# Sparse attention stage of an audio tower: key and weight columns spread by zero-stride matmul operands, exponentials read from PSUM, scan in single banks

**Trace summary.** The page is one execution under the profiler, slowest core; times in us unless marked ns, Lnnn a source line. Parts: engine busy times, 40 slices in busy tenths (PEclk is TensorE's granted clock), DMA queues, the critical chain, the costliest instruction groups (busy, mean ns, idle before and its releaser), DMA issues.

```text
span 6191.2 us, 70112 instructions
## 1 busy us (share of the span) xinstructions
PE 4537.7 (73%) x26128; PEld 2094.2 (34%) x26240; DVE 3566.3 (58%) x9069; ACT 2168.1 (35%) x3823; POOL 658.7 (11%) x698
## 2 busy tenths in 40 slices
PE   1867777778777687676786767867778677885777
PEld 0233332333323333233332333332333333333343
DVE  5655556555566555665556555656456555565655
ACT  1524235232442334332343323424234242352423
POOL 4200021000300003000030000300003000030000
PEclk9968788778887788877897868978789787896878
DMA  4000000000000000000000000000000000000000
GB/s 83 1 0 1 1 8 1 1 1 1 8 1 1 1 1 8 1 1 1 1 8 1 1 1 1 8 1 1 1 1 8 0 1 1 1 8 0 1 1 2
DMA packets 51320, 25.25 MB, mean 4 GB/s; under 512 B 45451, under 2 KB 49803, under 8 KB 50827
## 3 DMA queue, kind: packets, MB, share of 16 engines
q1 hardware_dynamic: 50955, 20.44, 1.6%
HBM read 16.02 MB, written 4.42 MB: 3 GB/s over the span
## 4 chain that ended last, share of the span: by engine, by line
PE 66%; DVE 23%; ACT 5%; issue 4%; DMA 1%; POOL 1%; SPq 0%; DVEq 0%
PE pair L629 8%; PE pair L601 7%; PE heads_bank L652 7%; PE pair L443 4%; PE pair L442 4%; PE pair L444 4%; PE pair L536 3%; DVE mc_t L1543 3%; PE heads_bank L851 2%; PE pair L889 2%; PE pair L730 2%; PE heads_bank L971 2%; PE pair L770 2%; PE turned_bank L629 2%; PE heads_bank L853 1%
## 5 line engine op out<-in xcount | busy, mean ns | idle before, releaser
L1543 DVE TENSOR_REDUCE mc_t<-pair 128x1 f32<-128x512 f32 (+3 forms) x1552 | 954.1, 658 | 365.6 <-PE pair L601 242.2
L1037 ACT ACTIVATE prob_t<-pair 128x512 f32<-128x512 f32 (+3 forms) x1528 | 800.0, 574 | 725.9 <-PE pair L629 396.3
L601 PE MATMUL pair<-arena 32*128 32x512 f32 (+3 forms) x3104 | 1003.8, 657 | 15.4 <-DVE prod L1900 14.6
L629 PE MATMUL pair<-q_t,arena 32*128 32x512 f32 (+3 forms) x3056 | 943.5, 619 | 0.0
L1247 POOL TENSOR_TENSOR stat<-stat,minus_half 128x4 f32<-128x4 f32 x208 | 220.6, 1063 | 5280.8 <-DVE stat L1488 5179.8
L536 PE MATMUL pair<-identb,arena 128*128 128x128 bf16 x1728 | 207.1, 308 | 667.9 <-ACT arena L1018 647.4
L652 PE MATMUL heads_bank<-prob_t,arena 128*9 128x512 f32 (+4 forms) x3584 | 455.3, 580 | 22.4 <-ACT prob_t L1037 16.8
L1682 DVE TENSOR_TENSOR arena<-arena,pair 128x1024 f32<-128x1024 f32 (+1 forms) x304 | 348.0, 1188 | 196.7 <-PE pair L770 195.4
L443 PE MATMUL pair<-xt,w_ab 128*128 128x512 bf16 (+2 forms) x1040 | 432.4, 416 | 15.3 <-issue 14.4
L444 PE MATMUL pair<-xt,w_ca 128*128 128x512 bf16 (+1 forms) x1016 | 418.5, 412 | 0.0
L1018 ACT ACTIVATE arena<-arena 128x512 bf16<-128x512 bf16 x144 | 90.7, 630 | 913.1 <-DVE arena L1501 913.1
(11 more groups left out here) (341 smaller groups left out, 7524.0 us busy)
## 6 DMA issues: line engine op xcount, KB each, us to landing
ahead<-in_x SPq DMA_DIRECT2D x18, 384.0 KB, 3.6
prob_t<-in_split SPq DMA_DIRECT2D x6, 512.0 KB, 3.5
skew<-prob_t SPq DMA_DIRECT2D x1, 2264.0 KB, 26.4
whole<-in_whole SPq DMA_DIRECT2D x1, 2099.0 KB, 7.8
out<-rows SPq DMA_DIRECT2D x16, 128.0 KB, 2.0
scan_t<-skew SPq DMA_DIRECT2D x1, 1224.0 KB, 6.5
rope<-in_whole SPq DMA_DIRECT2D x8, 64.0 KB, 2.8
prob_t<-in_split SPq DMA_DIRECT2D x16, 32.0 KB, 2.2
```

The lines of the kernel that those rows point to most:

```text
L601: mm = pe.matmul(ps[:, 0:cols], q[strip(h), it * P:(it + 1) * P], k[strip(h), 0:cols], start=True, stop=st != "causal")
L629: mm = pe.matmul(ps[:, c0:512], k[strip(h), jt * P:(jt + 1) * P], q[strip(h), c0:512], start=True, stop=st != "causal")
L1037: act.activation(pb, ps, ACT.Exp, scale=0.25 if st == "causal" else 1.0).then_inc(*pair.free(st, i, "e", jt, h))
L1543: dve.tensor_reduce(neg, ps, AX.X, ALU.max, negate=True).then_inc(*pair.free(st, i, "m", it, h))
```

**Old kernel.**

- Time of the kernel before, median of 3: 6195.26 us (6192.36 to 6197.36)
- Profiled execution, its own time: 6193.28 us
- Profiled execution, span: 6191.2 us
- Mean granted TensorE clock: 0.813
- Busy: PE / DVE / ACT / POOL: 4537.7 / 3566.3 / 2168.1 / 658.7 us
- Chain that ended last, by engine: PE 66%, DVE 23%, ACT 5%, issue 4%, DMA 1%, POOL 1%
- 1038 to 1068 us: granted clock, PE busy, DVE busy: 0.62, 7.39 us, 23.09 us
- 1068 to 1108 us: granted clock, PE busy, DVE busy: 0.71, 18.13 us, 25.61 us
- 1126 to 1153 us: granted clock, PE busy, DVE busy: 0.69, 20.16 us, 12.60 us

**Computes.**

```python
def _L0_attn_ref(x, ...):                         # x: (16, 512, 64)
    xn = jnp.tanh(alpha * x) * dyt_w + dyt_b
    xp = xn @ w_in.T + b_in                       # (16, 512, 128)
    xpn = xp / jnp.maximum(norm(xp), 1e-12)
    Q = xpn @ w_q.T + b_q                         # one number per token
    K = xpn @ w_k.T + b_k                         # one number per token
    aw = softmax(einsum('blk,bmk->blm', Q, K))    # (16, 512, 512)
    imp = aw.mean(axis=1)                         # importance of each token
    _, topk_idx = jax.lax.top_k(imp, 153)
    x_sparse = take_along_axis(xpn, topk_idx)     # the 153 rows, in order of importance
    x_conv = depthwise_conv4(x_sparse)
    # scan over the 153 rows with a 16-state linear recurrence, then read out by sigmoid(Cp)
    x_proc = scan(x_conv) @ w_out.T + b_out
    return zeros.at[topk_idx].set(x_proc) + x
```

**Modification.** It acts in `sparse` of TensorE, ScalarE and VectorE only. (1) `kb` is made by four matmuls whose stationary operand is one column of `K` broadcast with stride zero and whose moving operand is the identity; the diagonal matrix on VectorE is gone. (2) The maximum, the minimum and the exponentials read `kb` from PSUM; the copy to SBUF is gone. (3) ScalarE signals after each tile's exponential, VectorE takes a reciprocal per tile, and each `imp` matmul waits for its own tile and has the reciprocal column, stride zero, as its stationary operand. (4) Each token's own importance comes from four transposes of `imp` (`mine`) in place of a diagonal product and a reduction. For lane 1 the scaled copy of `imp` moves to ScalarE. (5) The copies of the gathered rows `xs` move from VectorE to ScalarE. (6) The scan takes six single banks in place of three pairs; `kb`, `imp`, `mine` and `xs` take single banks too.

```diff
--- before.py
+++ after.py
@@ -694,23 +694,31 @@
                 yield
 
                 pe.wait_ge(*pe_req.at(st, n, "kdiag"))
-                ps = pair.take(pe, st, n, "kb")
-                pe.matmul(ps[:, 0:512], W("ones"), L.att[:, 0, :], start=True, stop=True).then_inc(*pair.fill(st, n, "kb"))
-                yield
-
-                pe.wait_ge(*pe_req.at(st, n, "recip"))
-                ps = pair.take(pe, st, n, "imp")
+                ps = pair.take_one(pe, st, n, "kb")
                 for t in range(NT):
-                    mm = pe.matmul(ps[:, 0:512], L.att[:, 1, t * P:(t + 1) * P], L.hid[:, t, :], start=t == 0, stop=t == NT - 1)
+                    mm = pe.matmul(ps[:, t * P:(t + 1) * P], L.small[:, 1, t, 0:1].broadcast_to([P, P]), W("ident"), start=True, stop=True)
+                mm.then_inc(*pair.fill(st, n, "kb"))
+                yield
+
+                ps = pair.take_one(pe, st, n, "imp")
+                for t in range(NT):
+                    pe.wait_ge(*pe_req.at(st, n, ("recip", t)))
+                    mm = pe.matmul(ps, L.small[:, 4, t, 1:2].broadcast_to([P, P]), L.hid[:, t, :], start=t == 0, stop=t == NT - 1)
                 mm.then_inc(*pair.fill(st, n, "imp"))
+
+                pe.wait_ge(*pair.read(st, n, "imp"))
+                ps = pair.take_one(pe, st, n, "mine")
+                for t in range(NT):
+                    mm = pe.transpose(ps[:, t * P:(t + 1) * P], L.att[:, 3, t * P:(t + 1) * P], W("ident"))
+                mm.then_inc(*pair.fill(st, n, "mine"))
                 yield
 
                 pe.wait_ge(*pe_req.at(st, n, "perm"))
-                ps = pair.take(pe, st, n, "xs")
+                ps = pair.take_one(pe, st, n, "xs")
                 pv = L.perm
                 for c, m in ((0, P), (1, TAIL)):
                     for t in range(NT):
-                        mm = pe.matmul(ps[0:m, c * 512:c * 512 + EXP], pv[:, t, c * P:c * P + m], L.hid[:, 6, t * P:(t + 1) * P],
+                        mm = pe.matmul(ps[0:m, c * EXP:c * EXP + EXP], pv[:, t, c * P:c * P + m], L.hid[:, 6, t * P:(t + 1) * P],
                                        start=t == 0, stop=t == NT - 1)
                 mm.then_inc(*pair.fill(st, n, "xs"))
 
@@ -721,16 +729,13 @@
                 mm.then_inc(*pair.fill(st, n, "pt"))
 
                 pe.wait_ge(*pair.read(st, n, "xs"))
-                for b in range(3):
-                    ps = pair.take(pe, st, n, "scan", b)
-                    for k in range(2):
-                        s0, s1 = 6 * b + 3 * k, min(6 * b + 3 * k + 3, NST)
-                        if s0 < s1:
-                            o = ps[:, k * 512:k * 512 + (s1 - s0) * TOPK]
-                            pe.matmul(o, L.hid[:, 7, 0:P], scan_t[:, s0:s1, :].rearrange("p n t -> p (n t)"), start=True, stop=False)
-                            mm = pe.matmul(o.rearrange("p (n t) -> p n t", t=TOPK)[:, :, P:TOPK], L.hid[0:TAIL, 7, P:2 * P],
-                                           scan_t[0:TAIL, s0:s1, 0:TAIL], start=False, stop=True)
-                    mm.then_inc(*pair.fill(st, n, "scan", b))
+                for b in range(6):
+                    ps = pair.take_one(pe, st, n, "scan", b)
+                    s0, s1 = 3 * b, min(3 * b + 3, NST)
+                    o = ps[:, 0:(s1 - s0) * TOPK]
+                    pe.matmul(o, L.hid[:, 7, 0:P], scan_t[:, s0:s1, :].rearrange("p n t -> p (n t)"), start=True, stop=False)
+                    pe.matmul(o.rearrange("p (n t) -> p n t", t=TOPK)[:, :, P:TOPK], L.hid[0:TAIL, 7, P:2 * P],
+                              scan_t[0:TAIL, s0:s1, 0:TAIL], start=False, stop=True).then_inc(*pair.fill(st, n, "scan", b))
                 yield
                 pe.wait_ge(*pe_req.at(st, n, "conv"))
                 ps = pair.take(pe, st, n, "xo")
@@ -1082,10 +1087,19 @@
                 yield
                 act.wait_ge(*act_req.at(st, n, "soft"))
                 for t in range(NT):
-                    i = act.activation(L.hid[:, t, :], L.att[:, 2, :], ACT.Exp, bias=L.small[:, 3, t, 0:1], scale=L.small[:, 0, t, 0:1],
-                                       accum_out=L.small[:, 4, t, 0:1])
-                i.then_inc(*act_rsp.inc(st, n, "soft"))
-                yield
+                    i = act.activation(L.hid[:, t, :], pair.view_one(st, n, "kb"), ACT.Exp, bias=L.small[:, 3, t, 0:1],
+                                       scale=L.small[:, 0, t, 0:1], accum_out=L.small[:, 4, t, 0:1])
+                    i.then_inc(*act_rsp.inc(st, n, ("soft", t)))
+                act.nop().then_inc(*pair.free(st, n, "kb"))
+                yield
+                if n:
+                    act.wait_ge(*pair.filled(st, n, "imp"))
+                    copy(L.att[:, 3, :], pair.view_one(st, n, "imp"), scale=1.0 / TOK).then_inc(*pair.free(st, n, "imp"))
+                yield
+                act.wait_ge(*pair.filled(st, n, "xs"))
+                ps = pair.view_one(st, n, "xs")
+                copy(L.hid[:, 7, 0:P], ps[:, 0:P])
+                copy(L.hid[0:TAIL, 7, P:2 * P], ps[0:TAIL, P:2 * P]).then_inc(*pair.free(st, n, "xs"))
                 act.wait_ge(*pair.filled(st, n, "pt"))
                 ps = pair.view(st, n, "pt")
                 copy(L.hid[:, 4, :], ps[:, 0:512])
@@ -1725,31 +1739,28 @@
                     yield from stride(dve.tensor_reduce(S[:, k, :, 0:1], xq, AX.X, ALU.add))
                     yield from stride(dve.tensor_scalar(S[:, k, :, 0:1], S[:, k, :, 0:1], W("a_bq" if k == 0 else "a_bk"), None, ALU.add))
 
-                diag = L.att[:, 0, :].rearrange("p (t e) -> p t e", t=NT)
-                ident = bcast(W("ident"), [P, NT, P], 1)
-                finish(dve, dve.tensor_tensor(diag, ident, S[:, 1, :, 0:1].broadcast_to([P, NT, P]), ALU.mult), pe_req, st, n, "kdiag")
+                dve.nop().then_inc(*pe_req.inc(st, n, "kdiag"))
                 yield
                 dve.wait_ge(*pair.filled(st, n, "kb"))
-                finish(dve, dve.tensor_copy(L.att[:, 2, :], pair.view(st, n, "kb")[:, 0:512]), pair, st, n, "kb")
-
-                yield from stride(dve.tensor_reduce(S[:, 2, 0, 0:1], L.att[:, 2, :], AX.X, ALU.max))
-                yield from stride(dve.tensor_reduce(S[:, 2, 0, 1:2], L.att[:, 2, :], AX.X, ALU.min))
+                kb = pair.view_one(st, n, "kb")
+                yield from stride(dve.tensor_reduce(S[:, 2, 0, 0:1], kb, AX.X, ALU.max))
+                yield from stride(dve.tensor_reduce(S[:, 2, 0, 1:2], kb, AX.X, ALU.min))
                 yield from stride(dve.tensor_scalar(S[:, 3, :, 0:1], S[:, 0, :, 0:1], S[:, 2, 0, 0:1], None, ALU.mult))
                 yield from stride(dve.tensor_scalar(S[:, 3, :, 1:2], S[:, 0, :, 0:1], S[:, 2, 0, 1:2], None, ALU.mult))
                 yield from stride(dve.tensor_tensor(S[:, 3, :, 0:1], S[:, 3, :, 0:1], S[:, 3, :, 1:2], ALU.max))
                 finish(dve, dve.tensor_scalar(S[:, 3, :, 0:1], S[:, 3, :, 0:1], -1.0, None, ALU.mult), act_req, st, n, "soft")
                 yield
-                dve.wait_ge(*act_rsp.at(st, n, "soft"))
-                yield from stride(dve.reciprocal(S[:, 4, :, 1:2], S[:, 4, :, 0:1]))
-                recip = L.att[:, 1, :].rearrange("p (t e) -> p t e", t=NT)
-                finish(dve, dve.tensor_copy(recip, S[:, 4, :, 1:2].broadcast_to([P, NT, P])), pe_req, st, n, "recip")
-                yield
-                dve.wait_ge(*pair.filled(st, n, "imp"))
+                for t in range(NT):
+                    dve.wait_ge(*act_rsp.at(st, n, ("soft", t)))
+                    dve.reciprocal(S[:, 4, t, 1:2], S[:, 4, t, 0:1]).then_inc(*pe_req.inc(st, n, ("recip", t)))
                 imp = L.att[:, 3, :]
-                finish(dve, dve.tensor_scalar(imp, pair.view(st, n, "imp")[:, 0:512], 1.0 / TOK, None, ALU.mult), pair, st, n, "imp")
-
-                step(dve.tensor_tensor(diag, imp.rearrange("p (t e) -> p t e", t=NT), ident, ALU.mult))
-                step(dve.tensor_reduce(S[:, 5, :, 0:1], diag, AX.X, ALU.add))
+                if n == 0:
+                    dve.wait_ge(*pair.filled(st, n, "imp"))
+                    finish(dve, dve.tensor_scalar(imp, pair.view_one(st, n, "imp"), 1.0 / TOK, None, ALU.mult), pair, st, n, "imp")
+                yield
+                dve.wait_ge(*pair.filled(st, n, "mine"))
+                mine = pair.view_one(st, n, "mine").rearrange("p (t c) -> p t c", t=NT)[:, :, 0:1]
+                finish(dve, dve.tensor_copy(S[:, 5, :, 0:1], mine), pair, st, n, "mine")
                 for t in range(NT):
                     step(dve.tensor_scalar(prod[:, 0:512], imp, S[:, 5, t, 0:1], 0.0, ALU.is_gt, ALU.add, accum_out=S[:, 6, t, 0:1]))
                     c = (t + 1) * P
@@ -1764,23 +1775,18 @@
                 finish(dve, dve.tensor_tensor(L.perm, bcast(W("iota"), [P, NT, 160], 1), S[:, 7, :, 0:1].broadcast_to([P, NT, 160]),
                                               ALU.is_equal), pe_req, st, n, "perm")
                 yield
-                dve.wait_ge(*pair.filled(st, n, "xs"))
```

(33 more changed lines are left out.)

**Forecast.** The sparse stage was taken as a chain of dependent steps between engines, none saturated until lane 0's scan. Savings of 11 to 12.5 us a turn, about 95 us over eight turns, plus a little clock gain gave 6092 us, range 6045 to 6122.

**After the run.** The edit saved 2.6% of the run time.

The change makes the kernel faster by more than was forecast: 6031.73 us (median of 4 runs, 6027.96 to 6035.01) against 6194.38 us (4 runs of the kernel before beside them). The ratio is 0.9737, with a 95% interval of 0.9723 to 0.9752.

What follows compares the result with a forecast made beforehand.

Steps and rivals of the forecast that it cites:

- Behind that TensorE runs solid at clock 0.50: Sparse stage, from lane 0's scan on: TensorE stays busy at clock 0.50, so lane 1 shifts by the same 10 us.
- possible bonus: Lane 0's scan: if the clock rose earlier, it takes half as long, up to 6 us more a turn, counted a little.
- The chain: Sparse stage's dependent steps handed between engines: shortening them, with row copies and single banks, saves 11 to 12.5 us a turn.
- Removing the diagonal product and the copy of the key row: Before the exponentials: spreading K straight from its column takes off about 1.4 us.
- Starting the imp matmuls per tile: Lane 0's imp complete about 1081 to 1082.5; added transposes give back part, about 1 to 1.5 us.
- The ranking of a lane: VectorE: takes 9.7 us, loses about 1.4 us for a short copy; lane 0's permutation comes near 1092, not 1097.85.
- The start of the scan: Lane 0's scan on TensorE: starts at about 1098 instead of 1108.18, 10 us earlier.
- The row copies: Between lane 0's gather and scan: on ScalarE the copy no longer waits for VectorE to rank lane 1.
- The single banks: Scan output: VectorE begins after the first three states, about 1.4 us earlier at lane 1's pace.
- The way to the other side: TensorE idles 8 us in lane 0's ranking, clock stays 0.50, four stationary loads cost more: 6205 us; slower had chance 0.03.

**Why the prediction was too cautious.**

**The main cause of the measured outcome.** Of the 163 us gained, about 57 are the granted clock of TensorE over lane 0's scan and lane 1's gather, and about 106 are the rest, put down to steps and waits taken off the chain. The forecast gain of 103 us had some 95 for the chain and 8 for the clock, so the clock is 49 of the 60 us that it lacked. The 57 are shown twice. With the row copies put back on VectorE the new kernel takes 6113.87 us, and two useless matmuls a turn in the 2.5 us of idle time ahead of the scan bring that to 6057.17 us. And the old kernel, with fifteen useless matmuls a turn in its idle time and no step taken away, goes from 6195.71 to 6140.19 us. In both the scan starts within 0.4 us of where it did without them, and its matmuls take 1.04 us in place of 1.90 us, at a granted clock of 1.00 (2.4 GHz) in place of 0.50 (1.2 GHz). The 106 are two measured parts: 81 us with the row copies left on VectorE (6195 to 6114 us; the mean granted clock is 0.815 there, against 0.813), and 25 us for the earlier start of the scan (6057.17 to 6031.73 us). How much of the 81 is the clock elsewhere was not separated. The ends of the stage, counted from the turn's first Tanh on ScalarE in the third turn, give the same split: 103.3 in the old kernel, 91.5 with the row copies left on VectorE, 83.5 with the two added matmuls, 80.9 in the new kernel. So the clock is 8.0 of 22.4 us.

**The failed step: "Behind that TensorE runs solid at clock 0.50".** I read the clock of the old kernel over the scan and carried it into the new one, so that lane 1 was to shift by no more than lane 0. But that clock came from what TensorE did before it. The old trace, in windows of the second turn (lane 0's gather, the idle time behind it, its scan); the columns are stretch, length, busy us of PE, PE's weight loads, DVE, ACT and POOL, granted clock, DMA share and GB/s:

```profile
1098.00:1103.00 5.00, 5.00 (x22) 4.02 (x23) 4.65 (x15) 0.00 (x0) 0.00 (x0) 0.50 0.00 0
1103.50:1106.70 3.20, 0.00 (x0) 0.00 (x0) 2.95 (x14) 1.06 (x2) 0.00 (x0) 0.97 0.00 0
1107.00:1122.00 15.00, 13.82 (x25) 6.14 (x25) 5.63 (x16) 0.00 (x0) 0.00 (x0) 0.50 0.00 0
```

and the new one (gather, the scan of lane 0 with lane 1's gather, the scan of lane 1):

```profile
1075.00:1080.00 5.00, 5.00 (x22) 4.02 (x23) 4.61 (x19) 0.42 (x2) 0.00 (x0) 0.50 0.00 0
1080.50:1091.00 10.50, 10.50 (x50) 6.12 (x49) 9.54 (x28) 1.49 (x4) 0.00 (x0) 0.98 0.01 2
1091.00:1099.00 8.00, 8.00 (x31) 3.96 (x28) 5.60 (x15) 1.06 (x2) 0.00 (x0) 1.00 0.00 0
```

In the old kernel the clock rose to 1.00 just as TensorE ran out of work, because VectorE had yet to rank lane 1 before it copied lane 0's rows; it fell, and the scan of 13.8 us, though without a gap, ran at 0.50. With the copies on ScalarE the scan follows at once and has nearly the whole of the rise. I counted 6 us a turn for this as a possible bonus and let only about 1 us a turn of it into the sum. It came in every turn: from the start of lane 0's scan to the start of lane 1's scan the old kernel took 19.1 us, and the new one takes 10.6, a saving of 8.5 us, of which about 7 us stay in the turn. The Trainium skill, in "TensorE: Matmul & The Clock Gate", section "HAM oscillation — how this bites in real kernels", says that bursts of matmuls parted by long enough waits start over at the lower clock each time. These traces agree in the main: idle times of 2.53 us and more in front of the scan left it at 0.50 for most or all of its length (1.90 us a matmul), and with 0.83 us and less it ran at 1.00 (1.04 us). But the fall can come behind the wait: after 2.53 and 3.29 us of idle time the scan still began at 1.04 us a matmul, and only then, one to two us on, came those of 1.90 us.

**The chain was nearly right.** The sum said 11 to 12.5 us a turn without the clock; 106 us over eight turns is 13.2. Since 1.4 us of that sum were for the single banks and did not come (below), the terms that acted were put 2 to 3 us too low. Removing the diagonal product and the copy of the key row was put at 1.4 us before the exponentials, and they come 1.4 us earlier (27.6 against 29.0 us from the turn's first Tanh, third turn). Starting the imp matmuls per tile, and ranking without the diagonal product and reduction, was to bring lane 0's permutation some 6 us forward; the instruction that builds it starts 7.7 us earlier (42.6 against 50.4). The ranking of a lane takes 7.7 us, where I had counted some 8.5. The start of the scan was to be 10 us earlier and is 12.5 (49.1 against 61.6).

**The row copies were worth much more than a shorter wait.** With the other parts of the change in place, moving them to ScalarE starts the scan only 2.9 us earlier, but it is worth 82 us (6113.87 against 6031.73 us), 10.3 us a turn. On the old kernel the same move alone starts the scan 5.5 us earlier and is worth 84 us. The remaining parts without it give 6195 less 6114, 81 us. So the two halves of the change add up (84 and 81 against 163 us), and each is about half of the gain.

**The single banks were mis-sized.** I put 1.4 us a turn, 11 us in all, on letting VectorE begin after three states. The stage does end 1.5 us earlier by it (with the scan back in pairs the last addition ends at 82.4 in place of 80.9), but the kernel takes 6032.61 us with pairs and 6031.73 without. The lead is lost in the next stage, where the clock rises at the same moment in both traces (97.3 and 97.4 us): work that comes earlier is done at 0.50 before that rise. That reading is from the two traces; it was not tried by an experiment of its own. The whole change lost some behind the stage too: the stage is 22.4 us shorter (80.9 against 103.3) and the turn 20.4 (737.3 against 757.7).

The turns of the eight kernels measured here take on average 757.7 (old), 757.8 (old with eleven added matmuls), 750.9 (with fifteen), 747.6 (old with the row copies on ScalarE), 747.8 (new with them on VectorE), 740.6 (the same with two added matmuls), 737.3 (new) and 737.3 us (new with pairs). Against the old kernel each turn gained 0.3 to 3.3 us less than its stage. In the third turn of all eight the clock stands at 0.50 for about the last 5 us before the turn's first Tanh, whatever the turn's length, as if the turn kept step with the changes of the clock. Nothing was run to test that, but it limits how finely the gain can be split by launch times: up to some 25 us over eight turns were lost behind the stage.

**The way to the other side did not come.** I had feared that the longer idle time of TensorE during lane 0's ranking, and four stationary loads for one, would eat the gain. The idle time did not grow: in front of lane 0's gather it is 2.97 us, where it was 6.37, since the imp matmuls of lane 1 now run while VectorE ranks lane 0. The `kb` matmuls of both lanes take 3.78 us from the first start to the last end in either trace, at 0.50 in both, so four small ones with a zero-stride stationary operand cost no more than one wide one. Lane 0's gather starts at 0.50 as before, and the clock is back within the scan's first matmul (1.15 us).

**What to carry to other kernels.**

Don't carry a granted clock from one schedule to the next: read in the trace what TensorE did before the clock rose or fell, and price the matmuls behind a removed idle time at both levels. The most valuable wait to remove was here the one in front of the longest run of matmuls, though it was short, and a copy between two runs of matmuls belongs on an engine whose queue is free at that time. A lead of a microsecond or two in one stage may not reach the end, so look at a mark behind the next stage before you count it.

**What the runs showed of the hardware that I had not expected.**

- Matmuls that compute nothing of use made the kernel faster: fifteen a turn, 8 turns, 6195.71 to 6140.19 us.
- Behind an idle time of 2.53 us the clock was at 0.50 for the 16 us from 1840 to 1856 us, although TensorE was busy for all of them (new kernel with the row copies back on VectorE). The clock does not come back at once when the work does.
- A stage 2.5 us shorter (eleven added matmuls on the old kernel) and one 1.5 us shorter (single banks) changed the time of the whole turn by less than 0.3 us each.
